# A twelve-layer fused kernel: wide attention front rearranged with resident context tiles, and small-head attention with its output kept token-major

## What was changed

It has these parts. (1) In Heads the product of a unit is taken with the exponentials as the stationary operand and the 17 value columns as the moving one, so the output has tokens on the partitions at once; the ScalarE copy and the two transposes go, two PSUM banks alternate, the wait for the values stands after the first transposes, and batch 0's attention output is turned before the last product. (2) The turns of four layer norms are copied per batch. (3) In the wide layer, the four context tiles of batch 0 stay in SBUF for groups 0 to 7 (in the half of the key buffer that is filled later). (4) The front is reordered: the scores of unit 0 wait for each of the four key groups by itself, the normalization of group 4 comes before unit 0, and unit 0's largest values are turned and spread after the first projection of batch 1. (5) Units 1 to 7 are reordered on TensorE and ScalarE. (6) In every unit the spread comes after the last product instead of in the midst of them. (7) The start of the load of weight piece i + 2 on GpSimd moves behind the key scales of the unit. (8) Batch 0's norm statistics after the wide layer are taken before batch 1's last addition.

```diff
--- before.py
+++ after.py
...
+    @staticmethod
+    def tensor_batches(k, pe, n):
+        for b, bank in enumerate(Norm.BY_BATCH[n]):
+            pe.wait_ge(k.s("norm_xn"), 2 * n + b + 1)
+            turn_batch(k, pe, k.xn, b, bank, 0).then_inc(k.s("norm_turned"), 1)
+
+    @staticmethod
+    def scalar_batches(k, act, n):
+        for b, bank in enumerate(Norm.BY_BATCH[n]):
+            act.wait_ge(k.s("norm_turned"), Norm.turned_batches(n, b))
+            last = act.copy(k.xT[:, b].rearrange("p c t -> p (c t)"), k.ps[:, bank, 0:D])
+        last.then_inc(k.s("xT"), 1)
...
@@ -1136,7 +1160,10 @@
...
@@ -1162,19 +1189,11 @@
             _, _, b, kv = self.units[i]
             for a in range(2):
                 pe.wait_ge(*self.at("copied%d" % a, i + 1))
-            if i >= 1:
-                pe.wait_ge(*self.at("ot", i))
+            if i >= 2:
+                pe.wait_ge(*self.at("out", i - 1))
             for h in range(8):
-                g = h % 4 * 32
-                last = pe.matmul(k.ps[g:g + 17, 6, h // 4 * P:h // 4 * P + P], self.v[:, b, kv(h)], k.probT[:, h * P:(h + 1) * P], start=True, stop=True)
+                last = pe.matmul(self.output(i)[:, h], k.probT[:, h * P:(h + 1) * P], self.v[:, b, kv(h)], start=True, stop=True)
             last.then_inc(self.s("product"), 1)
-        def back(i):
-            pe.wait_ge(*self.at("ot", i + 1))
-            if i >= 1:
-                pe.wait_ge(*self.at("out", i))
-            for r in range(2):
-                last = pe.transpose(k.ps[:, 7, r * P:(r + 1) * P], self.ot[:, i % 2, r * P:(r + 1) * P], k.const("ident"))
-            last.then_inc(self.s("back"), 1)
         scores(0)
         scores(1)
         for i in range(n):
@@ -1182,10 +1201,11 @@
             turned(i, 1)
             if i + 2 < n:
                 scores(i + 2)
+            if i == 0:
+                values_ready()
+            if i == n - 1:
+                turn_first()
             product(i)
-            if i >= 1:
-                back(i - 1)
-        back(n - 1)
 
     def copy_prob(self, copy, eng, i, a):
         k = self.k
...
@@ -1230,13 +1242,12 @@
             dve.tensor_reduce(self.shift[:, i % 2], k.bank(2 * (i % 2), 1024, 2).rearrange("p (h t) -> p h t", h=8), AX.X, ALU.max,
                               negate=True).then_inc(self.s("max"), 1)
         def finish(i):
...
+            y = self.output(i)
+            dve.wait_ge(*self.at("product", i + 1))
+            inv = self.inv[:, i % 2]
+            o.step(dve.reciprocal(inv, y[:, :, 16]))
+            dve.tensor_tensor(out(i), y[:, :, 0:16].rearrange("p (g h) d -> p g h d", g=2), bc(inv, 2, 16).rearrange("p (g h) d -> p g h d", g=2),
                               ALU.mult).then_inc(self.s("out"), 1)
-        o.step(dve.memset(k.ps[:, 6, 0:256], 0.0))
-        dve.sem_inc(self.s("ones"), 1)
         maximum(0)
         maximum(1)
...
@@ -1861,7 +1875,7 @@
     EIGHT_AT = 18
     LAST_HEADS = {28: range(0, 4), 29: range(4, 8), 30: range(8, 11), 31: range(11, 13), 32: range(13, 14)}
     FIRST_VALUES = (0, 4, 1, 5, 2, 3)
-    KEY_BANKS = (6, 7, 4, 5, 6)
+    KEY_BANKS = (6, 7, 4, 5, 3)
...
         self.stage = big[:, 2048:4096].rearrange("p (s c m) -> p s c m", s=2, c=DC)
...
-        self.load(sp, dram, 0, 0, 0)
-        self.load(sp, dram, 0, 1, 1)
-        sp.wait_ge(s("w_v"), 2)
-        self.load(sp, dram, 0, 2, 0)
-        sp.wait_ge(s("w_v"), 4)
-        self.load(sp, dram, 0, 3, 1)
+        for i in range(4):
+            if i >= 2:
+                sp.wait_ge(s("w_v"), 2 * i - 2)
+            self.load(sp, dram, 0, i, self.tiles[:, i], i % 2)
 
...
-                sp.wait_ge(s("w_v"), early - 1 + g)
+            if g >= self.RESIDENT + 2:
+                sp.wait_ge(s("w_k"), g - 1)
+                sp.wait_ge(s("w_v"), g - 1)
             else:
-                sp.wait_ge(s("w_k"), g - 1)
-                if g - 2 >= early:
-                    sp.wait_ge(s("w_v"), g - 1)
-            self.load(sp, dram, b, i, g % 2)
+                sp.wait_ge(s("w_v"), 6)
+            self.load(sp, dram, b, i, self.stage[:, g % 2], g % 2)
             if g == self.FRONT + 8:
                 sp.wait_ge(s("w_x"), 12)
                 sp.dma_start(self.wo.rearrange("p h n -> p (h n)"), dram["w3o"]).then_inc(s("wo_in"), 16)
+
+    def tile(self, pe, g):
+        i = g % 4
+        if g < self.RESIDENT:
+            pe.wait_ge(self.k.s(f"w_stage{i % 2}"), 16 * (i // 2 + 1))
+            return self.tiles[:, i]
+        pe.wait_ge(self.k.s(f"w_stage{g % 2}"), 16 * (g // 2 - 1))
+        return self.stage[:, g % 2]
...
@@ -2116,26 +2135,31 @@
         self.key(pe, 3, 5)
         pe.wait_ge(s("w_heads"), 6)
         self.turn_heads(pe, 0, 2, 2)
-        self.turn_keys(pe, 0, 3)
-        self.key(pe, 4, 6)
+        self.key(pe, 4, 3)
+        self.turn_keys(pe, 0, 6)
         self.turn_keys(pe, 1, 7)
         pe.wait_ge(s("w_q"), 1)
         self.turn_heads(pe, 0, 3, 0)
-        self.turn_keys(pe, 2, 4)
         pe.wait_ge(s("w_q"), 2)
         self.turn_heads(pe, 0, 4, 1)
+        self.turn_keys(pe, 2, 4)
         self.turn_keys(pe, 3, 5)
 
     def scores(self, pe, u):
         k, s, (b, j) = self.k, self.k.s, divmod(u, QH)
         if j % 4 == 0:
-            pe.wait_ge(s("w_kt"), u + 4)
+            if u:
+                pe.wait_ge(s("w_kt"), u + 4)
             pe.wait_ge(s("w_q"), 5 if u == 0 else 5 * b + j // 4 + 2)
         q = self.q[b][:, j * P:(j + 1) * P]
         keys = k.kt[:, j // 4 * M:(j // 4 + 1) * M]
         for ch in range(MC):
             if u >= 1 and ch % 8 == 0:
                 pe.wait_ge(s("c3_shifted"), 2 * u - 1 + ch // 8)
+            if u == 0 and ch % 4 == 0:
+                pe.wait_ge(s("w_kt"), ch // 4 + 1)
+            if u == 0 and ch == 12:
...
@@ -2205,17 +2227,29 @@
             return
         if u >= 2:
             pe.wait_ge(s("c3_aT"), u - 1)
-        if g not in self.FIRST_VALUES:
-            self.value(pe, g, 5)
-        pe.wait_ge(s("w_kt"), g)
+        if u in self.TURN_AT:
+            self.turn_heads(pe, 1, self.TURN_AT[u], 5)
+        elif u in (1, 4):
+            self.value(pe, g, 5, range(0, 2))
+        if u < 8:
+            pe.wait_ge(s("w_kt"), g)
         if u < 6:
             self.project(pe, 1, u, 6)
+        if u == 0:
+            self.turn_largest(pe, u)
+            self.spread_largest(pe, u)
+        if u in (6, 7):
+            self.key(pe, g, 6)
         if u in self.TURN_AT:
-            pe.wait_ge(s("w_v_sb"), g + 1)
-            self.turn_heads(pe, 1, self.TURN_AT[u], 5)
+            pe.wait_ge(s("w_q"), 5 + self.TURN_AT[u] + 1)
+        if u >= 1:
+            self.value(pe, g, 5, range(2, 4) if u in (1, 4) else range(4))
         if u < 6:
             pe.wait_ge(s("w_heads"), 6 + u + 1)
-        self.key(pe, g, 6)
+        if u >= 8:
+            pe.wait_ge(s("w_kt"), g)
+        if u not in (6, 7):
+            self.key(pe, g, 6)
         if u == QH + 1:
             pe.wait_ge(s("w_v_sb"), g + 1)
             pe.wait_ge(s("wo_in"), 16)
@@ -2228,18 +2262,16 @@
         for u in range(self.UNITS + 1):
             if u < self.UNITS:
                 self.scores(pe, u)
+            if u >= 1:
+                self.product(pe, u - 1, range(0, 9))
             if u >= 2:
                 self.turn_last_output(pe, u)
-            if u >= 1:
-                self.product(pe, u - 1, range(0, 9))
-            if u < self.UNITS:
+            if 1 <= u < self.UNITS:
                 self.turn_largest(pe, u)
             if u >= 1:
-                self.product(pe, u - 1, range(9, 12))
-            if u < self.UNITS:
+                self.product(pe, u - 1, range(9, MC + 1))
+            if 1 <= u < self.UNITS:
                 self.spread_largest(pe, u)
-            if u >= 1:
-                self.product(pe, u - 1, range(12, MC + 1))
             self.between_tensor(pe, u)
...
         self.sum_squares(dve, 4)
+        self.normalize(dve, 4, self.key_bank(4))
         for u in range(self.UNITS + 1):
             if u < self.UNITS:
                 self.largest_of(dve, u, 0)
-            if u + F - 1 < self.GROUPS:
+            if F <= u + F - 1 < self.GROUPS:
                 self.normalize(dve, u + F - 1, self.key_bank(u + F - 1))
...
@@ -2362,20 +2400,22 @@
             if u == QH + 1:
                 dve.wait_ge(s("w_wo"), 1)
                 dve.tensor_tensor(k.x[:, 0], k.x[:, 0], k.ps[:, 5, 0:D], ALU.add).then_inc(s("w_added"), 1)
+        dve.wait_ge(s("w_added"), 1)
+        Norm.stats(k, dve, o, 0)
         dve.wait_ge(s("w_wo"), 2)
-        dve.wait_ge(s("w_added"), 1)
         o.step(dve.tensor_tensor(k.x[:, 1], k.x[:, 1], k.ps[:, 6, 0:D], ALU.add))
+        Norm.stats(k, dve, o, 1)
 
...
@@ -2388,8 +2428,11 @@
             if u >= self.EIGHT_AT:
                 eight.weights_gpsimd(pool, o, dram, u - self.EIGHT_AT)
             self.scales(pool, o, g)
+            if u >= self.EIGHT_AT:
```

(125 more changed lines are left out.)

79 lines of the change are left out of this document (32 added, 47 removed).

## What the kernel has to compute

```python
x = x + L2_attn(layernorm(x))    # 16 query heads of 16 features, 4 key/value heads, causal, output projection
x = x + L2_ffn(layernorm(x))     # sum of 8 linear maps
x = x + L3_xattn(layernorm(x), ctx)   # "wide": 16 query heads of 128 features, 4 key/value heads,
    # keys = 2,048 context keys (RMS-normed) and 128 own causal keys (RMS-normed, rotated)
    q = rope(rms_norm(x @ wq)); k = rope(rms_norm(x @ wk)); v = x @ wv
    k_ctx = rms_norm(ctx @ wk_ctx); v_ctx = ctx @ wv_ctx
    probs = softmax(q @ [k_ctx, k].T / sqrt(128) + mask)
    out = (probs @ [v_ctx, v]) @ wo
x = x + L3_attn(layernorm(x))    # differential attention: 32 maps of 8 features, pairs subtracted, RMS norm, projection
x = x + L3_ffn(layernorm(x))     # gated MLP on float8-rounded operands
```

## The kernel as it stood

| | value |
|---|---|
| median of 3 runs | 1151.47 us (1148.25 to 1151.93) |
| the profiled execution's own time | 1146.93 us |
| its span | 1145.0 us |
| TensorE matmuls busy | 1044.0 us (91%) |
| VectorE busy | 700.8 us (61%) |
| ScalarE busy | 505.3 us (44%) |
| GpSimd busy | 233.2 us (20%) |
| share of TensorE in the chain that ended last | 74% |
| L2_attn (first score to last product) | 583.3 to 600.3 us |
| wide layer, front (first projection to first score) | 618.4 to 648.5 us |
| wide layer, 33 steps of units | 648.5 to about 1075 us |
| one step of it: early (677.26 to 692.33) | 15.07 us |
| one step: middle (866.03 to 878.44) | 12.41 us |
| one step: late with the weight pieces (914.15 to 927.10) | 12.95 us |
| one small-head unit of L3_attn (transposes at 1101.63 to 1104.96) | 3.33 us |

### One profiled run, no edit

How to read it: one execution, slowest core, us unless ns; L and a number is a source line. 1 busy time by engine, 2 the same in 40 slices (tenths; PEclk the granted TensorE clock), 3 DMA queues, 4 the chain that set the end, 5 groups by cost and what they waited for, 6 DMA issues and landing times.

```text
span 1145.0 us, 23185 instructions
## 1 busy us (share of the span) xinstructions
PE 1044.0 (91%) x9488; PEld 847.0 (74%) x9488; DVE 700.8 (61%) x1333; ACT 505.3 (44%) x871; POOL 233.2 (20%) x356
## 2 busy tenths in 40 slices
PE   6988999979999879999988799989999999999785
PEld 3755788856667546767765688889999999999664
DVE  3655343267776368888644666766656466667366
ACT  3232131226767248888764423332332222332374
POOL 5601058102132000000011311210001133332120
PEclk9999999989999889999999999999999999999897
DMA  9621447536652417000131211121111121100000
GB/s 389 266 77 76 148 168 224 174 92 173 177 161 80 162 49 244 2 2 2 41 145 37 92 37 38 36 103 47 38 39 55 46 76 56 56 20 10 0 2 10
DMA packets 39332, 104.57 MB, mean 91 GB/s; under 512 B 4160, under 2 KB 12736, under 8 KB 37568
## 3 DMA queue, kind: packets, MB, share of 16 engines
q1 hardware_dynamic: 35328, 91.55, 24.2%
q0 software_dynamic: 2752, 9.44, 2.4%
q10 hardware_dynamic: 1152, 2.16, 0.5%
HBM read 87.93 MB, written 15.20 MB: 90 GB/s over the span
## 4 chain that ended last, share of the span: by engine, by line
PE 74%; DVE 12%; ACT 5%; POOL 4%; issue 3%; DMA 2%; DVEq 0%; SPq 0%; ACTq 0%; POOLq 0%
PE ps L2184 9%; PE ps L390 8%; PE ps L2139 7%; PE ps L1372 5%; PE ps L1723 5%; PE ps L383 4%; PE ps L2029 4%; PE ps L446 3%; PE ps L1714 3%; PE ps L1520 3%; PE ps L2043 2%; PE ps L1058 2%; PE ps L1531 2%; PE ps L1050 2%; DVE st L1649 2%
## 5 line engine op out<-in xcount | busy, mean ns | idle before, releaser
L2184 PE MATMUL ps<-vv,prob 128*128 128x129 f32 x1024 | 128.7, 275 | 0.0
L2184 PEld LDWEIGHTS ps<-vv,prob 128*128 128x128 f32 x1024 | 122.5, 192 | 0.0
L2307 DVE TENSOR_REDUCE probT<-ps 128x128 f32<-128x1024 f32 x64 | 82.6, 1290 | 28.8 <-PE ps L2139 20.8
L1649 DVE TENSOR_REDUCE st<-ps 128x1 f32<-128x512 f32 x128 | 83.5, 687 | 25.3 <-PE ps L1520 19.1
L2074 ACT ACTIVATE kt<-ps,w 128x512 f32<-128x512 f32 x32 | 22.0, 688 | 141.8 <-PE ps L2051 141.8
L390 PE MATMUL ps<-xT,big 128*128 128x256 f32 x352 | 79.6, 380 | 0.8 <-ACT xT L673 0.7
L2319 DVE TENSOR_TENSOR prob<-ps,probT 128x1024 f32<-128x1024 f32 x64 | 79.6, 1286 | 1.1
L2280 ACT ACTIVATE prob<-prob 128x1024 f32<-128x1024 f32 x64 | 70.7, 1107 | 19.6 <-DVE prob L2319 19.6
L1596 ACT ACTIVATE prob<-ps 128x1024 f32<-128x1024 f32 x64 | 65.7, 1028 | 27.8 <-PE ps L1531 26.1
L152 POOL TENSOR_SCALAR small<-small 128x4 f32<-128x4 f32 (+1 forms) x44 | 12.0, 272 | 322.2 <-DVE small L2081 175.3
L390 PEld LDWEIGHTS ps<-xT,big 128*128 128x128 f32 x352 | 66.5, 190 | 10.7 <-ACT xT L673 0.9
(11 more groups left out here) (457 smaller groups left out, 2214.4 us busy)
## 6 DMA issues: line engine op xcount, KB each, us to landing
big<-ctxT_in SPq DMA_DIRECT2D x36, 512.0 KB, 4.1
big<-blocks_in SPq DMA_DIRECT2D x22, 768.0 KB, 4.4
key_parts<-w POOLq DMA_DIRECT2D x16, 384.0 KB, 4.7
kt<-key_parts SPq DMA_DIRECT2D x32, 192.0 KB, 3.3
vv<-ctx_in SPq DMA_DIRECT2D x2, 2176.0 KB, 23.9
vv<-early_values SPq DMA_DIRECT2D x4, 1088.0 KB, 12.9
kt<-ctxT_in SPq DMA_DIRECT2D x2, 2048.0 KB, 11.4
kt<-key_parts SPq DMA_DIRECT2D x32, 128.0 KB, 3.1
```

The costliest lines, as they stand in the source:

```text
L1649: dve.tensor_reduce(self.mx[:, u % 2, n:n + 1], k.ps[:, n % 2, :], AX.X, ALU.max).then_inc(s("reduced"), 1)
L2184: last = pe.matmul(k.ps[:, 7, 0:DH + 1], self.prob(u)[:, ch * P:ch * P + P], v, start=(ch == 0), stop=(ch == MC))
L2307: dve.tensor_reduce(self.largest[:, h * P:(h + 1) * P], bank.rearrange("p (c t) -> p t c", t=P), AX.X, ALU.max).then_inc(s("c3_max"), 1)
```

## Forecast, written ahead of the run

TensorE was taken to bound the wide layer's middle units, with other engines also holding up early units, front and weight-piece units. Terms 5 - 2 + 2.5 + 6 + 6 + 2 - 4 gave 15.5 us gained: 1136 us, range 1124 to 1146.

## Measured

Run time stayed within half a per cent, down by 0.43%.

The changed kernel took 1145.27 us (median of 7 runs, 1141.44 to 1146.41) against 1150.94 us for the kernel before on the same chip (median of 7 runs; six lie between 1148.25 and 1151.93, one took 5146.56 us and doesn't move the median). The ratio is 0.9957 with a 95% interval of 0.9937 to 0.9978: faster by 5.7 us by the medians, by 2.5 to 7.3 us by the interval, where 15 us had been forecast.

The account below looks back on a forecast made before the run.

Parts of the forecast that it names:

- a net loss of 4 us: Small-head attentions: dearer products, less removed transposes and an earlier start of L3_attn, lose 4 us net.
- the tail of L2_attn: End of L2_attn: together with norms and statistics it was to give 2 us.
- The price of a product of one unit: Small-head attentions: 16 blocks of 128 stationary columns cost 1.8 us instead of 0.63, about 0.9 us more per unit net.
- That L2_attn would lose little: L2_attn: the dearer products cost little there, as TensorE was called nearly full only in L3_attn.
- L3_attn: Last small-head attention: 6 us lost to dearer products on a nearly full TensorE, with a start 2.2 us earlier.
- The spread behind all products: Wide layer: removes a 0.30 us wait for VectorE, about 5 us over 17 units; 2 us lost in the last units.
- The nine units with weight pieces: Wide layer: moving the load's issue saves about 0.9 us each, the later spread returns part; 2 to 3 us gained.
- Front and unit 0: Start of the wide layer: covered waits, a projection that may halve from 3.78 us and separate key groups save 6 us.
- Units 1 to 7: Early wide-layer units: reordering saves about 0.8 us each, 6 us in all.

## Afterwards

### Why the prediction was right in its direction and wrong in its size

The forecast was 1136 us with a range of 1124 to 1146; 1145.27 us lies at its upper edge, and the gain is 5.7 us instead of 15. The main cause is the small-head attention. With the old attention put back into the changed kernel the time was 1132.4 us, 12.9 us less; with the new attention alone in the kernel before it was 1160.9 us, 10.1 us more; by the ratios to the kernel before, the two differences are 10 and 14 us. The forecast had a net loss of 4 us for it. All else in the change together gains 18.4 us by the medians (1150.8 less 1132.4) and 15 us by the ratio of 0.987; the forecast had 19.5 us, some of it for the tail of L2_attn, which belongs to the attention.

The pair of traces puts the miss in stages. Counted from the first turn behind the layer ahead of L2_attn, where the first changed part begins, the changed kernel gains 6.4 us to the end, 9.1 us less than the 15.5 us of the sum. L2_attn is 5.2 us of that, the nine units with weight pieces 2.1 us and units 1 to 7 1.7 us; the other stages are each within 1.5 us of their terms and nearly cancel.

- **The price of a product of one unit** was right. The forecast took 16 stationary blocks of 128 columns at 0.11 us, 1.8 us instead of 0.63, and 0.9 us more per unit net; measured were 1.96 us in the timeline and 4.33 against 3.33 us between units of the last attention. Issued with half the blocks and the same output columns, the product took 1.08 us and the unit 3.44 us. The Trainium skill, "TensorE: Matmul & The Clock Gate", section "LDWEIGHTS (loading the stationary operand)", says that the load's time goes by the columns of the stationary operand, about P / 1.2 ns; an estimate worked out from that page's figure is 107 ns for 128 of them. At a granted clock of 1.00 the traces agree, with 1.81 us from the product's start to the start of the transposes behind it, over 16 instructions (113 ns) for 17 moving columns, and 112 ns for 129 moving columns in the wide layer. At 0.50 the same product took 3.40 us to the start of the transposes, 213 ns each, and there the measurement decides.
- **That L2_attn would lose little** was the step that failed: the forecast called TensorE nearly full in L3_attn alone and put nothing in the sum for L2_attn, though its own 0.9 us per unit would have been 3.6 us for the four units there. In the trace it went from 23.95 to 29.16 us, and from 22.39 us with the old attention in the otherwise changed kernel: about 6.8 us. The four products cost 1.3 us each at the full clock, 5.3 us. The low clock costs about as much again: between 603 and 614 us the changed kernel was granted 0.50, so two products took 3.56 us each instead of 1.96, eight transposes 1.95 instead of 1.07, and four instructions of the output projection 2.05 instead of 1.11: 5.0 us. The removed turns and waits and the shorter tail give 3.5 us back. With the old attention in the changed kernel, or with half the blocks, the same stretch has 1.00. The forecast priced every product at the full clock.
- **L3_attn** was forecast with 6 us lost in its units less 2.2 us from its earlier first score. It lost 7.0 us from first score to last projection (38.52 to 45.47 us), and of these about 2 us are the lower clock again (the last product took 3.56 us instead of 1.96, the transposes ahead of it 1.53 instead of 1.07), so the units by themselves lost about 5 us. It began 3.5 us earlier counted from its first projection: 2.2 us are the wait that the forecast named, and 1.3 us are that projection itself, 5.41 us at a clock of 0.68 instead of 6.71 us at 0.55. The net of 3.5 us is near the forecast's 4 us in part by luck, as the two shares of the clock were in no step.
- **The spread behind all products** was forecast to save 0.30 us in 17 units and to lose 2 us at the end. It saves 0.26 us (12.41 to 12.15) where TensorE bounds the units, in ten of them; the last units lost 1.0 us (46.45 to 47.49 us from the scores behind the last key group to the last output projection), and taking batch 0's statistics earlier gave 0.75 us of that back (4.55 to 3.80 us from there to the first projection of L3_attn).
- **The nine units with weight pieces** were forecast to give 2 to 3 us. They gave 0.4 us (12.95 to 12.91 us each). Moving the load's issue did shorten the gap on GpSimd from 1.22 to 0.36 us, but the later spread put as much (0.83 us) into the same loop: from the largest value of the second half to the second shift it was 4.67 us before and is 5.50 us now. With the spread in its old place and the load moved, those units took 12.46 us, bound by TensorE. The step that failed is the balance of these two terms: the forecast took the spread's share to be a part of the 0.9 us, and it was nearly all of it.
- **Front and unit 0** were forecast at 6 us and gave 7.4 us, 3.5 us up to the first score and 3.9 us in unit 0. The projection did halve, from 3.78 us at a clock of 0.50 to 1.98 us at 1.00, and covers VectorE's first maximum; but the scores ahead of it took 5.36 us at 0.68, instead of 3.84 us at 1.00. **Units 1 to 7** were forecast at 6 us from the reordering and gave 4.3 us with the later spread in it, 15.14 to 14.53 us each; no run takes these parts by themselves.
- **What no step had** is a shift of 4.8 us before anything that the diff names: the first turn behind L2_xattn's attention starts at 576.24 us instead of 571.48 us in the two profiled executions. It is largely the clock: 3.0 us of it are there early (one VectorE instruction starts at 138.59 us in the one and 141.59 us in the other), and between 80 and 110 us the granted clock was 0.89 in the changed kernel and 1.00 in the kernel before. Two kernels with the old wide layer have 571.5 and 572.1 us at this point, four with the new one 573.9 to 576.2 us, one execution each. The medians, 5.7 us apart, include executions of the kernel before that were slower than the profiled one. Whether the shift is chance or an effect of the changed program was not tried and stays open.

### What to carry to other kernels

Before two transposes and a copy are traded for an output that is already in the right layout, count the stationary columns that the swap loads: here 16 instructions went from 17 to 128 stationary columns, 0.63 to 1.96 us, and what was removed was 0.44 us. Ask in each stage who bounds it before a wait is moved: the same later spread gains 0.3 us per unit where TensorE is full, and costs 0.8 us where a loop through VectorE and GpSimd sets the pace. And a change of several parts should be priced part by part, as one of them gave back more than half of what the others had gained.

### What the runs showed of the hardware

In L2_attn the lower clock lasted longer with the full token-major product. Between 583 and 618 us the granted clock was 0.80, 0.85 and 0.85 in the three profiled kernels that have it (the changed one, the new attention alone in the kernel before, and the changed one with the spread back in the midst of the products), 0.95 in the kernel before, 1.00 with the old attention in the changed kernel, and 1.00 with half the stationary blocks. Over whole executions it was 0.963 to 0.971 in 7 runs of the changed kernel and 0.962 to 0.968 in 4 runs with the new attention alone, against 0.973 to 0.978 in 4 runs with the old attention in the changed kernel. The kernel before, run beside the experiments, had 0.968 to 0.981 but for one run at 0.833, and its times go with it: 1152.46 us at 0.968, 1141.17 us at 0.981, 1249.81 us at 0.833.

Busy time alone doesn't say when the clock falls. TensorE was busy for 32.24, 30.82 and 31.08 us of that stretch in the first three kernels, 25.97 us in the kernel before, 26.41 us with the old attention and 28.46 us with half the blocks, so a kernel with 28.46 us had 1.00 and one with 25.97 us had 0.95. The Trainium skill, "TensorE: Matmul & The Clock Gate", section "What's actually happening", says that the gate follows how busy the engine has been of late; the busy time over this stretch doesn't order these six kernels that way, but it grows by itself when the clock falls, so it doesn't decide the matter.

Nor does the wait ahead of it. In L2_attn of the changed kernel and in L3_attn of the kernel before with the new attention, the first slow product follows a wait of 0.72 us for a VectorE copy. In L2_attn of the changed kernel with the spread put back, and of the kernel before with the new attention, a product behind the same wait took 1.93 us, and the one after it 3.57 us. So what tips the clock isn't settled; its price is plain.
